# Preactivation convolution attention and Fourier mixing on one core: loads of x and residual placed between the fills of blocks 3 and 4, differences and weight pieces split between VectorE and GpSimd

### Which function is being tuned?

```python
def _L0_conv_ref(x, wq, bq, wk, bk, wv, bv, wb, bb):
    q = _conv2d(x, wq, bq, 1)       # 3 by 3
    k = _conv2d(x, wk, bk, 1)
    v = _conv2d(x, wv, bv, 1)
    bias = _conv2d(x, wb, bb, 3)    # 7 by 7
    attn = jnp.einsum('bchw,bcjw->bchj', q, k) / 16.0 + bias
    a = jax.nn.softmax(attn, axis=1)             # over the channels
    return jnp.einsum('bchw,bcjw->bchj', v, a)

def _L1_conv_ref(x, weights1, weights2):
    x_ft = jnp.fft.rfft2(x)
    lo = jnp.einsum('bixy,ioxy->boxy', x_ft[:, :, :16, :16], weights1)
    hi = jnp.einsum('bixy,ioxy->boxy', x_ft[:, :, -16:, :16], weights2)
    # put into a zero spectrum
    return jnp.fft.irfft2(out_ft, s=(H, W))

x = x + _L0_conv_ref(_gn(x), ...)    # _gn: group norm, 16 groups, no scale or shift
x = x + _L1_conv_ref(_gn(x), ...)
```

### What was edited?

The loads: the four loads of the next x stand behind the fills (block 3, phase 0), (3, 2), (4, 0) and (4, 1). The residual's first half goes into `dt` and stands behind the fill (3, 1), its second half into `xr` and stands behind (3, 3). The store of the Fourier modes moves from block 2 to block 5.

The engines: GpSimd takes phases 1 and 3 of `diff0` and `diff1`, all of `diff_edge`, and the last five of the eight pieces in which the softmax's exponentials are multiplied by the reciprocal of their sum (`weights`). VectorE keeps phases 0 and 2 and the first three pieces. The orders of VectorE and ScalarE change around them. On TensorE `gn1_mean` moves from the end of block 3 to block 4, behind its first two `conv_q`.

```diff
--- before.py
+++ after.py
@@ -59,6 +59,8 @@
 MBK = 512 // (4 * C)
 NMB = MPAIR // MBK
 NSL = 4
+PLACE_X = {(3, 0): 0, (3, 2): 1, (4, 0): 2, (4, 1): 3}
+WD = 3
 SLW = C * H // NSL
 
 N_RSQRT = 11
@@ -115,7 +117,7 @@
 
         af = xr[:, 0:2, :].rearrange("p u (r c k) -> p u r c k", r=2, k=NKX)
         smx = xr[:, 0:2, :].rearrange("p a b -> p (a b)")
-        res = [xr[:, u, :] for u in range(4)] + [dt[:, u // 2, (u % 2) * 512:(u % 2 + 1) * 512] for u in range(4)]
+        res = [dt[:, u // 2, (u % 2) * 512:(u % 2 + 1) * 512] for u in range(4)] + [xr[:, u, :] for u in range(4)]
 
         tmp = dt[:, :, :].rearrange("p a b -> p (a b)")
         src_all = src[:, :]
@@ -156,6 +158,8 @@
         s_bits = sem("s_bits")
         s_d0 = sem("s_d0")
         s_d1 = sem("s_d1")
+        s_p0 = sem("s_p0")
+        s_p1 = sem("s_p1")
         s_db = sem("s_db")
         s_hi0 = sem("s_hi0")
         s_hi1 = sem("s_hi1")
@@ -185,6 +189,7 @@
         s_exp = sem("s_exp")
         s_rc = sem("s_rc")
         s_attn = sem("s_attn")
+        s_attn_p = sem("s_attn_p")
         s_v2 = sem("s_v2")
         s_out_mm = sem("s_out_mm")
         s_xr = [sem(f"s_xr{k}") for k in range(NF)]
@@ -287,7 +292,9 @@
                 sp.dma_start(xin[q:P:SH, at:at + hi - lo, :], frm).then_inc(s_xin, 16)
 
             def next_x(n, q):
-                sp.wait_ge(s_d1, NPH * n)
+                sp.wait_ge(s_d1, 2 * n)
+                apart(sp)
+                sp.wait_ge(s_p1, 2 * n)
                 load_x(n, q)
 
             def fill(b, blk, ph):
@@ -309,9 +316,9 @@
 
             def load_res(n, k):
 
+                if k == 4:
+                    sp.wait_ge(s_rc, n + 1)
                 if k == 0:
-                    sp.wait_ge(s_rc, n + 1)
-                if k == 4:
                     sp.wait_ge(s_lo1, min(NPH * (n + 2), NPH * B) if isinstance(n, int) else NPH * (n + 2))
                 c0 = CB * k
                 for h in range(2):
@@ -339,13 +346,12 @@
                 for blk in range(NBLK):
                     for ph in range(NPH):
                         fill(b, blk, ph)
-                        if twice and blk == 2 and ph == 0:
+                        if twice and blk == 5 and ph == 0:
                             store_xf(b - 2)
-                        if more and blk == 3 and ph in (1, 2):
-                            next_x(b + 1, 2 * ph - 2)
-                            next_x(b + 1, 2 * ph - 1)
-                        if before and blk == 3 and ph == 3:
-                            for k in range(NF):
+                        if more and (blk, ph) in PLACE_X:
+                            next_x(b + 1, PLACE_X[blk, ph])
+                        if before and blk == 3 and ph in (1, 3):
+                            for k in range(2 * ph - 2, 2 * ph + 2):
                                 load_res(b - 1, k)
                         if before and blk == 5:
                             store_x1(b - 1, ph)
@@ -479,6 +485,40 @@
                 need(pool, s_out_mm, NF * n)
                 apart(pool)
                 pool.tensor_copy(v2[:, :], qkvb[:, 2, :]).then_inc(s_v2, 1)
+
+            def diff0(b, ph):
+                pool.wait_ge(s_x2, 3 * (b + 1))
+                if ph >= 2:
+                    pool.wait_ge(s_lo0, NPH * b + ph - 1)
+                elif not (isinstance(b, int) and b == 0):
+                    need(pool, s_x1_ev, NF * (b - 1))
+                one, two, op = row_pair(0, UW, ph)
+                pool.tensor_tensor(diff_buf(ph), one, two, op).then_inc(s_p0, 1)
+
+            def diff1(b, ph):
+                if ph >= 2:
+                    pool.wait_ge(s_lo1, NPH * b + ph - 1)
+                elif ph == 1:
+                    pool.wait_ge(s_lo0, NPH * (b + 1))
+                else:
+                    pool.wait_ge(s_lob, b + 1)
+                one, two, op = row_pair(UW + 2, UW, ph)
+                pool.tensor_tensor(diff_buf(ph), one, two, op).then_inc(s_p1, 1)
+
+            def diff_edge(b):
+                pool.wait_ge(s_lo0, NPH * b + 3)
+                apart(pool)
+                pool.wait_ge(s_x2, 3 * (b + 1))
+                for ph in range(NPH):
+                    one, two, op = row_pair(UW, 2, ph)
+                    pool.tensor_tensor(dt[:, 0, ph * 2 * W:(ph + 1) * 2 * W].rearrange("p (r w) -> p r w", w=W),
+                                            one, two, op).then_inc(s_db, 1)
+
+            def weights(n, f):
+                pool.wait_ge(s_rc, n + 1)
+                s3 = sc[:, f * 512:(f + 1) * 512].rearrange("p (c h) -> p c h", c=CB)
+                pool.tensor_tensor(s3, s3, rc[:, :].unsqueeze(1).to_broadcast([P, CB, H]), ALU.mult)\
+                    .then_inc(s_attn_p, 1)
 
             def scale_modes(n):
                 ch = Chain(pool, s_xf_ch, 6 * n)
@@ -499,16 +539,29 @@
                 step.then_inc(s_xf, 1)
                 pool.wait_ge(s_xf, 1 + n + 1)
 
-            def iteration(b, before, twice):
+            def iteration(b, before, twice, more):
                 if before:
                     keep_v(b - 1)
+                diff1(b, 1)
+                diff1(b, 3)
+                if before:
+                    for f in range(WD, NF):
+                        weights(b - 1, f)
                 if twice:
                     scale_modes(b - 2)
-
-            iteration(1, True, False)
-            for b in range(2, B):
-                iteration(b, True, True)
+                if more:
+                    diff0(b + 1, 1)
+                    diff0(b + 1, 3)
+                    diff_edge(b + 1)
+
+            diff0(0, 1)
+            diff0(0, 3)
+            diff_edge(0)
+            for b in range(B):
+                iteration(b, b >= 1, b >= 2, b < B - 1)
             keep_v(B - 1)
+            for f in range(WD, NF):
+                weights(B - 1, f)
             scale_modes(B - 2)
 
             pool.wait_ge(s_score_mm, NF * B)
@@ -523,12 +576,12 @@
         @block.scalar
         def _(act):
             def high0(b, ph):
-                act.wait_ge(s_d0, NPH * b + ph + 1)
+                act.wait_ge(s_p0 if ph % 2 else s_d0, 2 * b + ph // 2 + 1)
                 need(act, s_fill[ph], 16 * (NBLK * b - SH))
                 act.activation(windows(ph, 0, UW, 0), diff_buf(ph), ACT.Copy, scale=2.0 ** -LOG_LO).then_inc(s_hi0, 1)
 
             def high1(b, ph):
-                act.wait_ge(s_d1, NPH * b + ph + 1)
+                act.wait_ge(s_p1 if ph % 2 else s_d1, 2 * b + ph // 2 + 1)
                 need(act, s_fill[ph], 16 * NBLK * b)
                 act.activation(windows(ph, UW + 2, UW, 0), diff_buf(ph), ACT.Copy, scale=2.0 ** -LOG_LO)\
                     .then_inc(s_hi1, 1)
@@ -632,16 +685,18 @@
                 high1(b, 1)
                 first_b(n + 1)
                 if before:
-                    expo(b - 1, (0, 1))
+                    expo(b - 1, (0,))
+                high1(b, 2)
                 rows_out_q(n + 1, b, 1, True)
                 rows_out_b(n + 1, b, 1, True)
-                high1(b, 2)
+                if before:
+                    expo(b - 1, (1,))
 
                 first_q(n + 2)
+                high1(b, 3)
+                first_b(n + 2)
                 if before:
                     expo(b - 1, (2, 3))
-                first_b(n + 2)
-                high1(b, 3)
                 rows_out_q(n + 2, b, 2, True)
                 rows_out_b(n + 2, b, 2, True)
 
@@ -817,13 +872,6 @@
                 dve.wait_ge(s_hi0, NPH * b + ph + 1)
                 nc.vector.scalar_tensor_tensor(windows(ph, 0, UW, 1), windows(ph, 0, UW, 0), -(2.0 ** LOG_LO),
                                                diff_buf(ph), ALU.mult, ALU.add).then_inc(s_lo0, 1)
-
-            def diff_edge(b):
-                dve.wait_ge(s_lo0, NPH * b + 3)
-                for ph in range(NPH):
-                    one, two, op = row_pair(UW, 2, ph)
-                    nc.vector.tensor_tensor(dt[:, 0, ph * 2 * W:(ph + 1) * 2 * W].rearrange("p (r w) -> p r w", w=W),
-                                            one, two, op).then_inc(s_db, 1)
 
             def low_edge(b):
                 dve.wait_ge(s_hib, b + 1)
@@ -1029,9 +1077,9 @@
             gn1_scale(0)
             scale_x(0)
             for ph in range(NPH):
-                diff0(0, ph)
+                if ph % 2 == 0:
+                    diff0(0, ph)
                 low0(0, ph)
-            diff_edge(0)
             low_edge(0)
 
             def softmax_weights(n, first, last):
@@ -1056,32 +1104,28 @@
                 if before:
                     scores_out(b - 1)
                 low1(b, 0)
-                diff1(b, 1)
                 if before:
                     softmax_max(b - 1)
 
                 sums_q(n + 1)
                 if before:
-                    softmax_shift(b - 1, (0, 1))
+                    softmax_shift(b - 1, (0,))
+                diff1(b, 2)
                 sums_b(n + 1)
-                diff1(b, 2)
-                if before:
```

(60 more changed lines are left out.)

### What did one profiled run look like?

How to read it: one execution, slowest core, us unless ns; L and a number is a source line. 1 busy time by engine, 2 the same in 40 slices (tenths; PEclk the granted TensorE clock), 3 DMA queues, 4 the chain that set the end, 5 groups by cost and what they waited for, 6 DMA issues and landing times.

```text
span 2474.2 us, 103450 instructions
## 1 busy us (share of the span) xinstructions
PE 2223.0 (90%) x47760; PEld 2113.1 (85%) x47760; DVE 1723.1 (70%) x2958; ACT 957.4 (39%) x1409; POOL 106.8 (4%) x139
## 2 busy tenths in 40 slices
PE   0999999999898999899999999999999999677885
PEld 0999999999898989898989999999999999666442
DVE  6458686868687777778786868687768684645443
ACT  1344444344353534344444444434444343102441
POOL 0000000000000000000000000000000000200000
PEclk6999999999999999999999999999999999868998
DMA  2657565656657574748475666565656656285999
GB/s 68 253 188 245 208 232 210 221 209 209 233 189 254 180 272 171 281 159 276 167 269 196 230 226 227 223 231 209 227 218 218 246 183 229 70 216 101 332 334 330
DMA packets 279496, 540.73 MB, mean 219 GB/s; under 512 B 67424, under 2 KB 199200, under 8 KB 274080
## 3 DMA queue, kind: packets, MB, share of 16 engines
q1 hardware_dynamic: 279072, 534.21, 62.6%
HBM read 118.90 MB, written 69.21 MB: 76 GB/s over the span
## 4 chain that ended last, share of the span: by engine, by line
PE 76%; DVE 8%; DMA 6%; SPq 5%; issue 3%; ACT 1%; POOL 0%; DVEq 0%; POOLq 0%
PE ps L1248 35%; PE ps L1214 19%; PE ps L1287 5%; PE ps L1276 5%; PE ps L1263 5%; DVE st L774 3%; PE ps L1298 2%; DMA xr<-in_x 2%; PE ps L1408 2%; SPq L446 2%; PE ps L1384 1%; DMA src<-x_scratch 1%; DMA dd<-src 1%; SPq L287 1%; SPq L320 1%
## 5 line engine op out<-in xcount | busy, mean ns | idle before, releaser
L1248 PE MATMUL ps<-wbo_s,dd 128*128 128x96 f16 (+2 forms) x5120 | 577.7, 198 | 32.2 <-issue 32.1
L1214 PE MATMUL ps<-wqg_h,dd 128*128 128x96 f16 x4096 | 548.9, 207 | 44.8 <-DMA dd<-src 33.5
L1248 PE MATMUL ps<-wbo_l,dd 128*128 128x96 f16 (+2 forms) x5120 | 577.4, 198 | 8.6 <-issue 8.5
L1248 PE MATMUL ps<-wbo_h,dd 128*128 128x96 f16 (+2 forms) x5120 | 577.8, 198 | 0.3 <-issue 0.3
L1214 PE MATMUL ps<-wqg_s,dd 128*128 128x96 f16 x4096 | 549.5, 207 | 7.4 <-issue 7.2
L1214 PE MATMUL ps<-wqg_l,dd 128*128 128x96 f16 x4096 | 549.1, 207 | 0.0
L1248 PEld LDWEIGHTS ps<-wbo_s,dd 128*128 128x128 f16 x5120 | 474.0, 98 | 35.1 <-issue 35.1
L1248 PEld LDWEIGHTS ps<-wbo_l,dd 128*128 128x128 f16 x5120 | 471.7, 98 | 10.5 <-issue 10.3
L1248 PEld LDWEIGHTS ps<-wbo_h,dd 128*128 128x128 f16 x5120 | 477.8, 98 | 0.0
L1214 PEld LDWEIGHTS ps<-wqg_h,dd 128*128 128x128 f16 x4096 | 409.5, 100 | 43.0 <-issue 43.0
L1248 PE MATMUL ps<-wbe_l,dd 128*128 128x64 f16 (+1 forms) x5120 | 437.2, 186 | 1.1 <-issue 0.7
(11 more groups left out here) (141 smaller groups left out, 3559.5 us busy)
## 6 DMA issues: line engine op xcount, KB each, us to landing
dd<-src SPq DMA_DIRECT2D x512, 660.0 KB, 4.5
x_scratch<-sc SPq DMA_DIRECT2D x60, 512.0 KB, 6.1
xin<-in_x SPq DMA_DIRECT2D x32, 608.0 KB, 7.5
xin<-in_x SPq DMA_DIRECT2D x32, 560.0 KB, 7.3
xr<-in_x SPq DMA_DIRECT2D x128, 128.0 KB, 6.2
dt<-in_x SPq DMA_DIRECT2D x128, 128.0 KB, 2.9
src<-x_scratch SPq DMA_DIRECT2D x4, 2048.0 KB, 11.8
v<-x_scratch SPq DMA_DIRECT2D x4, 2048.0 KB, 13.3
```

Source lines behind the costliest of these rows:

```text
L1214: last = mm(ps[:, 2 * k + j, i * T3:(i + 1) * T3], dd[:, at + t:at + t + W], wqg[part][:, ph, :], start=(ph == 1 and i + part == 0), stop= ...
L1248: last = mm(dst, dd[:, at + t:at + t + W], mov, start=start, stop=True, skip_group_check=True)
```

### How fast was the old version?

| | |
|---|---|
| time, median of 3 runs | 2480.79 us (2479.55 to 2484.39) |
| profiled execution, its own time | 2476.0 us |
| its span | 2474.2 us |
| TensorE matmul (PE) busy | 2223.0 us, 90% |
| TensorE weight load (PEld) busy | 2113.1 us, 85% |
| VectorE (DVE) busy | 1723.1 us, 70% |
| ScalarE (ACT) busy | 957.4 us, 39% |
| GpSimd (POOL) busy | 106.8 us, 4% |
| mean granted clock of TensorE | 0.955 |
| chain that ended last | PE 76%, DVE 8%, DMA 6%, SyncE's queue 5%, issue 3% |

### Did it help?

The kernel now needs 1.9% more time.

The change makes the kernel slower: the median is 2525.48 us (2519.05 to 2542.11, 4 runs) against 2482.3 us (2479.55 to 2484.39, 4 runs) of the kernel before. The ratio is 1.0188, with a 95% interval of 1.0154 to 1.0223 (the medians alone, divided, give 1.0174). The profiled execution has a span of 2524.9 us, 50.7 us more than that of before.

What follows compares the result with a forecast made beforehand. The prediction took TensorE to set the pace, busy for all but about 7 us of each 129.5 us image, so only its gaps could be won. 2480.8 - 11 - 26 - 14 + 3 = 2433 us, range 2402 to 2470.

Steps and rivals of the forecast that it cites:

- The change spreads the loads: Around block 3: half of the residual is there before the attention product, the rest comes from block 3's start.
- the statistics' wait: TensorE waiting for the statistics of the next x: some 26 of 29.7 us were to go.
- the matmul's own move: The statistics' matmul moves behind two convolution groups of block 4, claimed to be about 7 us of further work.
- The residual's wait: TensorE waiting for the residual add in the attention product: 11 of 14.1 us expected back.
- The issue gaps: Gaps between convolution matmuls, 60 us in all: a quarter, 14 us, expected back, since the same bytes still move.
- The engines: VectorE sheds four differences of 1.2 us, their edges and five weight pieces an image, which only protects the gains.
- The way to a slower kernel: GpSimd takes over twice the estimate beside busy VectorE; each image waits 5 us, wins 3; about 2510 us; slower 0.10.
- GpSimd's pieces: Estimated at 1.9 us for a difference of 1024 and 1.0 us for a weight piece; five pieces, 5 us, fit.
- The term of 3 us for the first differences: The unhidden first differences were to add perhaps 3 us to the time.
- the prediction's assumption that instructions arrive late: In the issue gaps TensorE does nothing while the DMA engines are full, mid-group; instructions were taken to arrive late there.

### Why was the prediction wrong?

The prediction was 2433 us, a gain of 48 us; the kernel took 2525.48 us, 1.9% more than before. The range and the direction failed.

**The main cause.** The last load of the next image's x is issued too late. Before the change it stood ahead of all of the residual. After, it stands behind the fill (4, 1) and behind two batches of eight residual DMAs, which take 7.20 and 7.45 us of SyncE in the trace. There it is issued 14.2 us later in the image at least and lands 8.12 us after that; VectorE's 4.85 us of statistics follow, and TensorE waits. VectorE's waits for x grew from 1.1 to 79.2 us over the run, TensorE's for the statistics from 29.7 to 58.7. With x alone moved ahead of the residual the kernel took 2476.85 us (0.9999 of before); with the loads alone put back, 2477.22 us (1.0006). With the residual in four DMAs in place of sixteen, the same bytes at the same places, it took 2480.45 us (1.0008). In that kernel the last load of x was issued only 3.9 us earlier than after the change, but TensorE's wait for it had been 3.1 us in the image read. So fewer issues gave back some 4 of the 14 us; the other 10 stayed, with 5.87 us of residual issues left and the place behind the fills of block 4. Each of the three runs takes away all of the 1.9%, while the engine split stays in.

**"The change spreads the loads", and 26 of the 29.7 us of the statistics' wait expected back.** This was the step that failed: in place of 26 us won, 29.0 us were lost. The prediction saw the matmul move to a later place and took its input to be there. It looked at the bytes and at when the DMA engines were full, and priced neither the issues nor the wait of a load behind them in the queue. The profile before already had the price: sixteen residual issues in 8.09 and 6.38 us, harmless there, since x was ahead of them. The sum also had the matmul's own move wrong: two convolution groups, which it put at about 7 us, are 48 matmuls and take 2.05 us in the trace, against the 14.2 us by which the input moved. And 16.3 of the 29.7 us are one wait at the start, which no place inside the images can touch: it is 15.9 to 16.1 us in all the kernels with x early. Only 13.4 us were to be had.

**The residual's wait, 11 of 14.1 us expected back.** It became 16.9 us. The residual is there in time: VectorE's 11.0 us of waits for it are gone from the trace. But VectorE itself comes late to the add. Its three weight pieces ran beside GpSimd's five and took 1375 ns each, twice their 682 ns of before (below). With x alone moved ahead of the residual the wait is 1.8 us and the piece 862 ns; there TensorE stops in front of these pieces and VectorE starts them when GpSimd is nearly done, so part of that wait may only have moved. No run took the pieces alone back.

**The issue gaps, 14 of 60 us expected back.** In these gaps between convolution matmuls TensorE waits for nothing that the list of waits names. They fell by 13.2 us, as forecast, but not for the better: the waits for fills rose by 18.8 us. With the store of the modes moved by one place the fills' wait fell by 18.4 us, the issue gaps rose by 13.8, and the time stayed (2525.79 us). The two trade with each other, and a gain in one of them alone is none.

**The engines, expected only to protect the gains.** The way to a slower kernel that the prediction did name, pieces on GpSimd taking over twice their estimate, is not what happened, though its 2510 us lie near the measured time. With the split undone and the loads left in their new places, the kernel took 2542.81 us, so the split was worth some 17 us there. It was not the cause: with the split in and the loads put back, the loss was gone. Yet GpSimd's pieces were dearer than estimated: 2.4 to 2.8 us for a difference of 1024 against 1.9, and 1.4 us for a weight piece against 1.0. The term of 3 us for the first differences was nothing: with the loads put back, the copy of v that opens the second image starts at 161.79 us, before the change at 162.74.

**Where the gain went.** Even with x ahead of the residual the kernel is only as fast as before. There the statistics' wait is 13.8 us lower, the residual's 13.4 (both lines of the add) and the issue gaps' 23.5, and the fills' wait is 41.1 us higher (74.6 against 33.5). The last part of the kernel and the second group norm wait some 11 us more, and the sum of all of TensorE's waits is 233.0 us against 231.8. So most of the waits that the prediction meant to remove were removed, and came back in front of the fills. The places of the loads are not the reason: with the loads put back where they stood the fills' wait is 60.1 us, the issue gaps 46.1 against 60.4, and the time 1.0006 of before.

What the issue gaps are, the traces do show. The profile's DMA records have a queue of their own for instructions, with packets of 16 KB. In the kernel before, TensorE stops in the middle of a group from 1139.63 to 1142.28 us; such a packet is on its way from 1139.99 to 1140.95 and TensorE goes on 1.33 us after it. Busy time of the microsecond in which both begin (us, then PE, PEld, DVE, ACT, POOL, granted clock, DMA share, GB/s), and the instruction queue in it (packets, MB, share of 16 engines):

```profile
1139.00:1140.00 1.00, 0.63 (x15) 0.48 (x12) 1.00 (x3) 0.00 (x0) 0.00 (x0) 1.00 0.84 344
```

```profile
q8 instruction: 1, 0.02, 6.0%
```

It is so in nearly every case. Of the issue gaps of 1 us and more between 60 and 2150 us, 24 of 25 end 1.2 to 1.6 us after an instruction packet has landed in the kernel before, 24 of 24 in the kernel after, and 14 of 14 with x ahead of the residual; of all moments of that stretch, only 7% lie that long after such a packet. So the prediction's assumption that instructions arrive late in these gaps holds. Whether that is because the loads fill the DMA engines was not tried, and why the waits for fills grow as the others shrink stays open.

### What carries over to other kernels?

A load costs its place in the issuing queue as well as its bytes: before moving a batch of small DMAs, read the queue's own timeline, count the time of the issues, and look at which load now stands behind them, and behind which fills, and when its consumer needs it. Compare how far the input of a moved instruction moves with how far the instruction moves. In a list of waits, take out the one long wait at the start before calling the sum a gain per image, and judge by the total of the waits, since one kind can turn into another.

### What did the runs show of the hardware?

In the kernel after, an issue on SyncE costs no more for a large DMA than for a small one: the fill of 660 KB 0.52 us, a load of x of 560 to 608 KB 0.53 us, a residual load of 128 KB 0.62 to 0.64 us (medians), with single ones up to 2.3 us. It is no constant either: in the kernel before, where two loads of x follow each other, the median of a load of x is 1.11 us. The Trainium skill, DMA: Bandwidth & Descriptors, "Issuing engines are not separate DMA queues", calls the time that a sequencer takes to initiate a DMA usually small relative to the DMA itself. Here 0.62 us stands beside 3.7 us to landing, which agrees for one DMA; but a batch of eight holds the queue for 7.2 us, and two of them stood ahead of the last load of x.

VectorE and GpSimd slow each other when both multiply the softmax's pieces. Groups by line and form of the kernel after, 60 to 2100 us (busy us, mean ns, idle before):

```profile
L520 POOL TENSOR_TENSOR sc<-sc,rc 128x512 f32<-128x512 f32 x75 | 102.8, 1405 | 154.2 <-DVE rc L963 154.2
L506 POOL TENSOR_TENSOR dt<-xin 128x1024 f32<-128x1024 f32 x31 | 87.8, 2834 | 517.2 <-DVE src L896 517.2
L496 POOL TENSOR_TENSOR dt<-xin 128x1024 f32<-128x1024 f32 x30 | 71.8, 2392 | 831.8 <-DVE xin L859 476.3 <-DVE src L873 355.5
L1089 DVE TENSOR_TENSOR sc<-sc,rc 128x512 f32<-128x512 f32 x45 | 59.6, 1375 | 0.0
```

The same of the kernel before:

```profile
L1041 DVE TENSOR_TENSOR sc<-sc,rc 128x512 f32<-128x512 f32 x120 | 74.6, 682 | 0.0
```

VectorE's piece takes 1375 ns on average beside GpSimd and 682 ns alone; with the split undone it is 685 ns again. GpSimd's piece takes 1271 ns while VectorE is idle and 1720 ns beside two of VectorE's pieces, one of which takes 1757 ns (the kernel after, 1160.88 to 1166.78 us). By the busy times above, eight pieces cost VectorE 5.0 us an image before (74.6 us over 15 images), and three cost it 4.0 us after, so that handing over five of eight saved 1.0 us. VectorE's own differences stayed at 1218 ns, but between 60 and 2100 us none of them ran beside an instruction of GpSimd, so they say nothing of this. The Trainium skill, SBUF — State Buffer, "Who interferes with whom", says that a VectorE instruction with two SBUF inputs contends with a GpSimd instruction that reads SBUF. The trace agrees, by the doubling.
